# Attention with a relative bias: the near bias of every head added by VectorE, none by TensorE

**Trace summary.** The page is one execution under the profiler, slowest core; times in us unless marked ns, Lnnn a source line. Parts: engine busy times, 40 slices in busy tenths (PEclk is TensorE's granted clock), DMA queues, the critical chain, the costliest instruction groups (busy, mean ns, idle before and its releaser), DMA issues. The chain is left out here.

```text
span 360.9 us, 4518 instructions; the slowest of 8 cores (350.0 to 360.9 us)
## 1 busy us (share of the span) xinstructions
PE 266.0 (74%) x1461; PEld 151.9 (42%) x1461; DVE 238.3 (66%) x621; ACT 177.4 (49%) x373; POOL 158.1 (44%) x124
## 2 busy tenths in 40 slices
PE   6898969879997896977968999973963352276292
PEld 1787811333443343232335578862430111175181
DVE  0862659889768966844617929997292889797500
ACT  1122751274674585477842543331539597980020
POOL 6551080029999999940020000000024589993030
PEclk9999965599999999899898899995788555578568
DMA  6799479600009008030000000000000000000000
GB/s 186 224 248 250 150 161 298 127 0 3 1 24 168 2 0 263 15 120 4 2 0 0 0 2 0 3 0 0 29 0 1 0 1 0 2 0 1 1 0 23
DMA packets 14241, 20.81 MB, mean 58 GB/s; under 512 B 6217, under 2 KB 11001, under 8 KB 13698
## 3 DMA queue, kind: packets, MB, share of 16 engines
q1 hardware_dynamic: 13234, 19.13, 20.0%
q10 hardware_dynamic: 976, 1.33, 1.5%
HBM read 18.01 MB, written 2.50 MB: 57 GB/s over the span
## 5 line engine op out<-in xcount | busy, mean ns | idle before, releaser
L1392 DVE CUSTOM_DVE_ANT_0 psum<-psum,bias_q 128x640 f32<-128x640 f32 x80 | 64.8, 839 | 15.2 <-PE psum L240 14.9
L1508 ACT ACTIVATE arena<-psum 128x512 f32<-128x512 f32 x70 | 39.9, 598 | 25.9 <-DVE psum L1414 23.5
L240 PE MATMUL psum<-arena 114*128 114x512 bf16 (+1 forms) x160 | 42.2, 359 | 9.8 <-DMA arena<-qk_dram 3.6
L1414 DVE TENSOR_TENSOR psum<-psum,bias_q 128x256 f32<-128x256 f32 (+3 forms) x73 | 34.9, 496 | 14.6 <-PE psum L1331 13.3
L1620 POOL TENSOR_TENSOR bias_k<-bias_q,arena 128x512 f32<-128x512 f32 x26 | 32.1, 1267 | 17.2 <-ACT bias_q L1810 12.8
L1804 ACT ACTIVATE psum<-arena,a_rep 128x512 f32<-128x512 f32 (+1 forms) x64 | 31.7, 531 | 12.0 <-DVE late L1932 6.8
L1686 PE MATMUL psum<-arena,picks 96*128 96x128 bf16 (+1 forms) x59 | 15.6, 380 | 29.7 <-ACT bias_q L1810 16.1
L1331 PE MATMUL psum<-arena 114*128 114x512 bf16 (+3 forms) x80 | 28.1, 374 | 3.0 <-ACT bias_k L1508 1.9
L1932 DVE CUSTOM_DVE_ANT_0 psum<-psum,bias_k 128x512 f32<-128x512 f32 x32 | 21.9, 703 | 10.6 <-POOL bias_k L1620 5.9
L1967 POOL MEMSET late<- 128x512 f32 x1 | 0.5, 524 | 61.9 <-POOLq L86 61.9
L240 PEld LDWEIGHTS psum<-arena 114*128 114x128 bf16 x160 | 11.6, 104 | 37.3 <-DVE small L1392 19.0
(11 more groups left out here) (209 smaller groups left out, 605.7 us busy)
## 6 DMA issues: line engine op xcount, KB each, us to landing
bias_q<-strip_dram SPq DMA_DIRECT2D x4, 768.0 KB, 9.1
arena<-in_x SPq DMA_DIRECT2D x4, 512.0 KB, 9.1
arena<-qk_dram SPq DMA_DIRECT2D x12, 160.0 KB
arena<-qk_dram SPq DMA_DIRECT2D x20, 80.0 KB, 2.0
wfc<-in_wfc SPq DMA_DIRECT2D x1, 1024.0 KB, 18.6
wpj<-in_wpj SPq DMA_DIRECT2D x1, 1024.0 KB, 10.2
late<-in_wfc SPq DMA_DIRECT2D x1, 1024.0 KB, 7.2
late<-in_wpj SPq DMA_DIRECT2D x1, 1024.0 KB, 10.4
```

Of the source, the lines that this page charges most:

```text
L240: last = pe.matmul(out[:, a:min(a + 512, n)], lhsT, rhs[:, a:min(a + 512, n)], start=start, stop=stop)
L1392: dve.tensor_tensor_reduce(out=slot(e)[:, 0:L], in0=slot(e)[:, 0:L], in1=bias_q[:, w0:w0 + L], scale=1.0, scalar=LOWEST, op0=ALU.add, op1= ...
L1414: dve.tensor_tensor(ps, ps, left, ALU.add).then_inc(biased, 1)
L1508: act.activation(probs[k % 2 * per_kt + hh], slot(e)[:, 0:BANK], ACT.Exp).then_inc(exp_done, 1)
```

**Timings so far.**

- time, median of 3: 364.31 us (363.41 to 364.34)
- the profiled execution: 362.46 us, span 360.9 us on core 1
- spans of the cores: odd 358.4 to 360.9 us, even 350.0 to 351.1 us
- busy over the span: PE 266.0, DVE 238.3, ACT 177.4, POOL 158.1 us
- exponentials (L1508), 512 wide: 70 of them into one arena, 598 ns each; idle before them 25.9 us, 23.5 of it ended by DVE L1414
- maxima on VectorE (L1392): 80, 839 ns each; idle before them 15.2 us, 14.9 ended by PE
- near additions on VectorE (L1414): 73, 496 ns each; idle before them 14.6 us, 13.3 ended by PE L1331

**Computes.**

```python
scores = jnp.einsum('bhqd,bhkd->bhqk', q, k) * scale          # 16 heads of 16 channels, 640 tokens
bias = rel_bias_table[relative_position_bucket(mem - ctx)]    # one value for each distance and head
scores = scores + jnp.transpose(bias, (2, 0, 1))[None]
attn = jax.nn.softmax(scores, axis=-1)
out = jnp.einsum('bhqk,bhkd->bhqd', attn, v)
```

**Patch.** All exp units get their near bias from VectorE (L1414). TensorE computes each with one matmul of 512 columns. The making of the three parts is gone, three passes on ScalarE and two on GpSimd, and with it the waits for it.

```diff
-PE_ADDED = PE_HEADS[:-1]
...
-            return near_queries(kt)[1] > BANK if j == HG else g * HG + j not in PE_ADDED
+            return near_queries(kt)[1] > BANK if j == HG else True
...
-            sp.wait_ge(near_parts, 3)
...
-            def near_left(part):
-
-                pool.wait_ge(near_parts, part + 1)
-                left = prep["near_pe"] if part else near[:, PE_HEADS[0]::HG, :]
-                pool.tensor_tensor(prep["near_pe"], left, bias_parts[:, :, part, :], ALU.add)\
-                    .then_inc(near_rest, 1)
-
-            near_left(0)
...
-            near_left(1)
...
-                        if g == 0 and hh == 0:
-                            pe.wait_ge(near_parts, 3)
                     lhsT = stack[0:ROWS, s, 1, hh, keys]
-                    q0, q1, x0 = near_queries(kt)
-                    a, z = (q0, min(q1, BANK)) if g * HG + hh in PE_ADDED else (BANK, BANK)
-                    for c0, c1 in ((0, a), (z, BANK)):
-                        if c0 < c1:
-                            last = pe.matmul(slot(e)[:, c0:c1], lhsT, stack[0:ROWS, s, 0, hh, c0:c1],
-                                             start=True, stop=True)
-                    if a < z:
-                        for part in range(3):
-                            pe.matmul(slot(e)[:, a:z], neg_ident[:, :],
-                                      bias_parts[:, PE_HEADS.index(g * HG + hh), part, x0 + a - q0:x0 + z - q0],
-                                      start=part == 0, stop=False)
-                        last = pe.matmul(slot(e)[:, a:z], lhsT, stack[0:ROWS, s, 0, hh, a:z],
-                                         start=False, stop=True)
+                    last = pe.matmul(slot(e)[:, 0:BANK], lhsT, stack[0:ROWS, s, 0, hh, 0:BANK], start=True, stop=True)
                     last.then_inc(full, 1)
...
-            def near_part(part):
-
-                if part:
-                    act.wait_ge(near_rest, part)
-                left = prep["near_pe"] if part else near[:, PE_HEADS[0]::HG, :]
-                act.activation(bias_parts[:, :, part, :], left, ACT.Copy, scale=-1.0)\
-                   .then_inc(near_parts, 1)
...
-            near_part(0)
             act.wait_ge(prep["fc_in"], 16)
             take_abs(range(KC))
-            near_part(1)
-            near_part(2)
```

More of the change, by code:

```diff
@@ L1055, in attention @@
                "full", "biased", "exp_done", "value_done", "max_done", "split_done", "turn_done",
-               "kept", "den_ready", "den_done", "chain", "proj_bias_in", "near_parts", "near_rest",
+               "kept", "den_ready", "den_done", "chain", "proj_bias_in",
                "a_exp", "ternary_done", "padded", "picked", "pj_in") as \
@@ L1060, in attention @@
              value_done, max_done, split_done, turn_done, kept, den_ready, den_done, chain,
-             proj_bias_in, near_parts, near_rest, a_exp, ternary_done, padded, picked, pj_in):
+             proj_bias_in, a_exp, ternary_done, padded, picked, pj_in):
         part_out = (high_out, mid_out, low_out)
@@ L1230, in _ @@
             step(pool.tensor_scalar(prep["scale"], prep["scale"], 1e-5, None, ALU.max))
-            pool.wait_ge(near_parts, 3)
             step(pool.tensor_scalar(prep["half"], prep["scale"], 0.5, None, ALU.mult))
```

**Effect.** Slower: a run takes 1.8% more time than it did.

The changed kernel takes 369.98 us (median of 4, 367.89 to 371.64) against 363.86 us before, on the same chip: a ratio of 1.018, 95% interval 1.0124 to 1.0236. It is slower by 6.1 us.

What follows compares the result with a forecast made beforehand. It took a ring of TensorE, VectorE and ScalarE passing PSUM tiles, about 72 to 165 us, as the bound, no engine owning it all. Additions cost 4.5 us, TensorE returns 2 us: 364.3 + 2.5 = 366.8 us, between 362.6 and 370.5 us.

Steps and rivals of the forecast that it cites:

- first reason: In the attention stretch, about 72 to 165 us, VectorE's 15 additions, about 7.0 us, delay its next maxima; TensorE waits with them.
- first term: VectorE's 15 additions between about 72 and 165 us delay the maxima; about two thirds of 7.0 us, 4.5 us, reach the end.
- A step of it: Around 119 us, where VectorE runs without a gap, an addition delays the next maximum by its full length, 119.33 to 119.97 us.
- second term: Removing 45 bias matmuls, 5 to 7 us of TensorE's time, gives back 2 us where TensorE is the full engine.
- full stretches: From 110 to 130 us VectorE is busy 17.43 of 20 us; from 90 to 110 us TensorE is busy 19.64.
- the split of the bias into parts lies off the path: The splitting by ScalarE and GpSimd ends at 56.5 us, before the first exponential near 73 us; VectorE's maxima set the pace.
- strongest way to the other side: TensorE limits most of the stretch, VectorE's idle time swallows the additions, 3 us return: 361.3 us; faster by over 0.3%: 0.21.
- the exponential's longer way: In the attention units, a bias on TensorE skips VectorE's queue on the way to ScalarE; no size of its own given.

**Why the prediction was right or wrong.**

The main cause: the change slowed the attention stage in two ways. On the four odd cores it grew from 110.2 to 117.8 us. Of these 7.6 us, 3.1 us (standard error 0.4) are the price of 15 more additions in VectorE's queue, net of what TensorE gave back, and 4.5 us are TensorE's clock: the time that a core's record shows at half speed (1.2 instead of 2.4 GHz) in this stage rose from 7.7 to 18.8 us, and each us of it costs 0.40 us. The stages of 28 odd cores in seven kernels fit a constant for each kernel and this one slope with a root mean square residual of 0.38 us. The two shares come from this fit of one profiled execution each. That both causes are real is shown by two other runs, told below: one without the additions, and one with TensorE's work put back.

- The forecast was a slower kernel, 366.8 us in a range of 362.6 to 370.5; measured were 369.98 us, near the upper end. The direction and its first reason held; the loss was 6.1 us and not 2.5. That the range took in a loss whose larger part the prediction had no term for is luck.
- The first term was that VectorE's additions delay the maxima behind them, and that two thirds of their 7.0 us, 4.5 us, reach the end. The kind held and the size was a little large. With nobody adding this bias (that part of the computation left out) the kernel took 363.95 us, so the additions carry the whole 6 us of loss, clock included. At equal clock they are worth 110.2 - 106.2 = 4.0 us without TensorE's products and 110.4 - 107.1 = 3.3 us beside them. A step of it was read too large: an addition was said to delay the next maximum by its full length, but in the rows of before that were given for it the two start 0.64 us apart (119.33 and 119.97 us), and the addition lasts 0.73.
- The second term was that TensorE's freed time gives 2 us back. It was too large. At equal clock it is 107.1 - 106.2 = 0.9 us (standard error 0.3) where VectorE doesn't add, and nothing (110.4 against 110.2) where it does. The size of the work wasn't what was wrong: the products had been put at 5 to 7 us of TensorE's time, and their records on core 1 cover 7.9 us. Little of it was waited for. In the time of the kernel it gave nothing that can be seen: without the products and without the additions the ratio to before was 1.0004 (0.9971 to 1.0038).
- The step that failed is one that the prediction didn't have: its rows of before show a clock of 1.00 in the full stretches, and it put nothing for a fall. With the products taken away TensorE does less and waits more (from 73 to 90 us it was busy for 12.79 us instead of 14.30 on the same core), and in the stretch from 90 to 110 us of the changed kernel its clock was 0.83. Put back as work that is overwritten at once, with VectorE still adding everything, the 45 products made the kernel faster: 365.64 us, against 371.01 us for the same kernel without them (on two chips; the ratios to the kernel before were 1.0105 and 1.0258), with 6.0 instead of 24.0 us at half clock on an odd core. The split of the bias into parts was made in both.
- The Trainium skill, page "TensorE: Matmul & The Clock Gate", Part 1, says that the chip sets this clock by how busy TensorE has been of late, and gives 1.2 and 2.4 GHz as the two states to be seen. The traces agree: the 45 products alone took an odd core from 24.0 to 6.0 us at half clock, and the records of all seven kernels hold 1.0 and 0.5 and nothing else.
- That the split of the bias into parts lies off the path held: the first exponential starts at 74.0 us before and 74.1 us after, and the changed kernel with the split kept took 371.0 us.
- The strongest way to the other side, 361.3 us by 3 us of TensorE's time and VectorE's idle time swallowing the additions, failed on both halves: of the additions' 7.0 us only 3.0 to 3.7 us did not reach the end of the stage, and TensorE's time came back as less than 1 us.
- Not settled: whether an addition costs by VectorE's time or by the exponential's longer way. Additions that no exponential waited for, put into the kernel before at the same 15 places, cost 6.0 us at equal clock (371.24 us in all), but they lasted 15.8 us and not 7.0. So the first way exists; its share is open.
- Nor is it a rule that more matmuls help. With the same 45 products in the units of the third heads the clock was held up too (a mean of 0.843 on the odd cores, against 0.826 without any), and still the kernel took 372.07 us: the products' own price there was 4.6 us at equal clock. In one such unit VectorE waited 1.40 us for the scores, 0.50 us of it for the products ahead of them. Why they cost nothing that can be seen in the first heads' units and 4.6 us in the third heads' was not tried further.

**What to carry to other kernels.**

Where TensorE waits for other engines in part of its time, work taken from it can lower its granted clock, and everything that it still does on the path gets longer: read the clock by window before, and ask whether what is left keeps it up. An off-load is worth only the time by which the freed engine is waited for; in a ring in which every engine waits for the next, 7 us of new work cost 3 to 4 us and the work removed gave less than 1. To part a clock loss from a work loss, compare cores that ran the same instructions at unequal clocks: the slope between them estimates the price of the clock.

**What the runs showed of the hardware.**

In one run VectorE made 15 more additions whose two inputs both lie in SBUF and whose result nobody reads. Beside a busy GpSimd one of them took up to 2.30 us on core 1, where an addition of PSUM and SBUF of width 384 took 0.57 us. The 15 of that core:

```profile
L1391 DVE TENSOR_TENSOR idle<-bias_q x15: 289/800/2298, 74.1 to 169.2; 128x256 f32<-128x256 f32 x6, 128x384 f32<-128x384 f32 x6, 128x128 f32<-128x128 f32 x3
```

Shortest, median and longest are 289, 800 and 2298 ns. The trace shows what parts them. Here is the longest, and one of the same width after GpSimd had finished:

```profile
132.21 2.37 POOL L1240 TENSOR_TENSOR wfc<-wfc,late 128x1024 f32<-128x1024 f32 x1
...
132.69 2.30 DVE L1391 TENSOR_TENSOR idle<-bias_q 128x384 f32<-128x384 f32 x1
...
160.22 0.55 DVE L1391 TENSOR_TENSOR idle<-bias_q 128x384 f32<-128x384 f32 x1
```

Over all eight cores, 74 of the 120 additions started while GpSimd was in a tensor_tensor with both inputs in SBUF. Every one of them ended 0.15 to 0.49 us after that operation did, and they took up to 2.54 us. The other 46, among them 18 that met only a tensor_scalar of GpSimd's with one input in SBUF, took 0.29, 0.42 and 0.55 us (medians by width), 0.75 us at most. The Trainium skill, page "SBUF — State Buffer", section "Who interferes with whom", says that a VectorE instruction with two SBUF inputs contends with a GpSimd instruction that reads SBUF. The trace agrees for GpSimd's tensor_tensor; beside its tensor_scalar, which reads SBUF too, it shows no such wait.

In the kernel in which VectorE adds the bias of all heads and TensorE's products are overwritten, the even cores started their attention at 80.6 us instead of 71.8 us (means). The gap is at the very start, between the first matmul and the second, in code that the edit doesn't touch. TensorE on core 2:

```profile
7.81 1.19 PE L487 MATMUL psum<-y_ft,late 1*128 1x512 f32 x1 [7.81 <-issue]
16.08 2.92 PE L487 MATMUL psum<-y_ft,late 1*128 1x512 f32 x3 [7.08 <-issue]
```

Nothing that the profile shows was waited for in those 7.08 us; the other even cores had the same gap, and the even cores of the kernel before had none. With the products in the third heads' units all four even cores had it too, and their attention started at 78.3 us; in the four other kernels none had it. In four of the ten executions of the kernel at 365.64 us an even core was the slowest, so this time is if anything too high. The cause of the gap wasn't tried.
